# Two-layer decoder: in the small attentions, the first half is normalised ahead of the sums of the last two tiles

## The diff under test

In the VectorE program of `attend`, the normalisation of tiles 0 to 3 (`apply(0, 0, applied)`) moves from behind the second variance to behind the sum and statistics of tiles 4 and 5, ahead of those of tiles 6 and 7. Nothing else is touched.

```diff
                     sum_and_stats(0)
                 if t == NT - 1:
                     variance(0)
-            for g in range(1, len(GROUPS)):
+            sum_and_stats(1)
+            apply(0, 0, applied)
+            for g in range(2, len(GROUPS)):
                 sum_and_stats(g)
             variance(1)
-            apply(0, 0, applied)
             apply(0, 1, applied)
             if len(outs) > 1:
                 for half in range(2):
```

## The computation

```python
x = _layernorm(x + L0_attn(x))        # 16 heads of 8, causal, then 8 inner tanh steps and a GELU MLP
x = _layernorm(x + L0_xattn(x, ctx))  # 16 heads of 8
x = _layernorm(x + L0_ffn(x))         # ternary weights, 8-bit activations, depthwise conv
x = _layernorm(x + L1_attn(x))        # 16 heads of 64 (another function of the kernel)
x = _layernorm(x + L1_xattn(x, ctx))  # 16 heads of 8
x = _layernorm(x + L1_ffn(x))         # causal attention with rotary, 16 heads of 8, then 8 experts, top 2
```

```python
attn = softmax(scores) @ v            # per head
y = x + attn @ wo
m, v = mean(y, -1), var(y, -1)
out = (y - m) * rsqrt(v + eps)        # in the last one: y * rsqrt(mean(y * y) + eps)
```

## Where the time went without the edit

| | |
|---|---|
| time, median of 3 runs | 515.2 us (514.72 to 518.39) |
| profiled execution, its own time | 519.55 us |
| its span | 517.7 us |
| granted TensorE clock | 0.893 |
| PE busy | 428.9 us (83%), x4166 |
| DVE busy | 360.2 us (70%), x770 |
| ACT busy | 290.1 us (56%), x499 |
| POOL busy | 189.3 us (37%), x151 |

### One profiled run, no edit

The page is one execution under the profiler, slowest core; times in us unless marked ns, Lnnn a source line. Parts: engine busy times, 40 slices in busy tenths (PEclk is TensorE's granted clock), DMA queues, the critical chain, the costliest instruction groups (busy, mean ns, idle before and its releaser), DMA issues. The chain is left out here.

```text
span 517.7 us, 10799 instructions
## 1 busy us (share of the span) xinstructions
PE 428.9 (83%) x4166; PEld 290.2 (56%) x4166; DVE 360.2 (70%) x770; ACT 290.1 (56%) x499; POOL 189.3 (37%) x151
## 2 busy tenths in 40 slices
PE   2999785997992446798999787979996999999991
PEld 1466321474562234477877644644565788888881
DVE  2487497556789699536654657979787787777764
ACT  1687583536780746367676446832873466666630
POOL 5552196727414000135452145226413024444401
PEclk9999898699896655589999989989997899999996
DMA  3720000002000000020000000000003033221101
GB/s 96 196 71 4 0 0 3 0 6 47 3 2 1 0 1 0 12 56 9 18 23 8 4 1 2 1 2 1 1 3 89 6 127 115 83 97 47 42 0 41
DMA packets 23356, 15.73 MB, mean 30 GB/s; under 512 B 9525, under 2 KB 22026, under 8 KB 23306
## 3 DMA queue, kind: packets, MB, share of 16 engines
q1 hardware_dynamic: 22994, 14.95, 9.9%
q10 hardware_dynamic: 312, 0.10, 0.1%
HBM read 14.49 MB, written 0.56 MB: 29 GB/s over the span
## 5 line engine op out<-in xcount | busy, mean ns | idle before, releaser
L475 POOL TENSOR_TENSOR Kx<-KT,head_of 128x1024 f32<-128x1024 f32 x32 | 61.2, 1924 | 45.2 <-PE psum L681 30.3
L570 DVE TENSOR_REDUCE mx<-psum 128x16 f32<-128x1024 f32 x32 | 39.1, 1222 | 28.2 <-PE psum L681 28.0
L1881 DVE TENSOR_TENSOR psum<-psum,sg 128x512 f32<-128x512 f32 x48 | 33.4, 700 | 22.6 <-PE psum L1296 14.3
L282 POOL TENSOR_TENSOR rstd<-var,minus_half 128x4 f32<-128x4 f32 x12 | 12.3, 1026 | 87.7 <-DVE var L257 87.7
L1841 ACT ACTIVATE sg<-psum 128x512 f32<-128x512 f32 x48 | 28.6, 596 | 23.7 <-PE psum L1296 23.4
L701 PE MATMUL psum<-identf,Pr 128*128 128x128 f32 x256 | 35.9, 285 | 6.9 <-ACT Pr L503 6.7
L1294 PE MATMUL psum<-XH,WH 128*128 128x512 f32 x96 | 39.2, 408 | 0.5 <-DVE PL L1885 0.5
L503 ACT ACTIVATE Pr<-Pr 128x1024 f32<-128x1024 f32 x32 | 33.8, 1057 | 10.0 <-DVE Pr L579 6.5
L1295 PE MATMUL psum<-XL,WH 128*128 128x512 f32 x96 | 38.9, 405 | 0.0
L517 ACT ACTIVATE PT<-psum 128x512 f32<-128x512 f32 x64 | 35.0, 596 | 7.0 <-PE psum L701 5.5
L1296 PE MATMUL psum<-XH,WL 128*128 128x512 f32 x96 | 38.8, 404 | 0.0
(11 more groups left out here) (308 smaller groups left out, 1079.8 us busy)
## 6 DMA issues: line engine op xcount, KB each, us to landing
weight<-routing_rows SPq DMA_DIRECT2D x8, 512.0 KB, 4.5
We<-in_L_ffn_wg_dram SPq DMA_DIRECT2D x8, 192.0 KB, 2.5
We<-in_L_ffn_wu_dram SPq DMA_DIRECT2D x8, 192.0 KB, 2.8
We<-in_L_ffn_wd_dram SPq DMA_DIRECT2D x8, 192.0 KB, 3.8
QKr<-in_L_attn_w_qkv_dram SPq DMA_DIRECT2D x32, 32.0 KB, 1.9
X<-in_x_dram SPq DMA_DIRECT2D x1, 512.0 KB
ffw<-in_L_attn_ff_w_dram SPq DMA_DIRECT2D x2, 256.0 KB, 3.3
C<-in_ctx_dram SPq DMA_DIRECT2D x1, 512.0 KB, 4.5
```

The lines of the kernel that those rows point to most:

```text
L475: pool.tensor_tensor(Kx[:, t % 2, :, :], KT[:, tile_cols(t)].unsqueeze(1).to_broadcast([P, 8, P]), ch["head_of"][:, :].unsqueeze(2).to_bro ...
L570: dve.tensor_reduce(mx[:, s, :], scores_of(s), AX, ALU.max).then_inc(max_done, 1)
L1881: dve.tensor_tensor(psum[:, HC + c, :], psum[:, HC + c, :], sg[:, c, :], ALU.mult).then_inc(prod_done, 1)
```

## Expected

VectorE was taken as the limit, the moved block delaying GpSimd's second root in each attention: 1.1 + 1.0 + 1.1 + 0.9 = 4.1 us on 515.2 gave 519.3, kept as 519.0 us, 8 times in 10 between 516.3 and 521.3.

## Measured

New time over old: 1.0068, so slower.

With the change the kernel takes 519.5 us (median of 14 runs, 518.5 to 521.7) against 516.2 us before (14 runs, 513.2 to 522.1). The ratio is 1.0068, with a 95% interval of 1.0042 to 1.0095: slower by 3.5 us (2.2 to 4.9), outside the noise and under 1%. The prediction was 519.0 us.

What follows compares the result with a forecast made beforehand.

Steps and rivals of the forecast that it cites:

- VectorE had no idle time in the new place: Third attention, from tile 7's sum at 342.50 us: VectorE is the limit, so the moved block postpones later work about 1.1 us.
- the block was almost free in the old place: Behind the second variance it filled GpSimd's second root (1.66 us, third attention); VectorE idled only another 0.76 us.
- four terms of the sum: Delay of the second half by the block's length in each attention: 1.1, 1.0, 1.1 and 0.9 us, together 4.1 us.
- the 1.0 us taken for the second: Second attention: block length of 1.0 us, taken by likeness to the others.
- The 0.3 us taken off: Whole kernel: 519.3 us lowered to 519.0 us, since a stage may absorb a little of the delay.
- the earlier first half changes nothing for TensorE: First half ready over a microsecond earlier, but in-order TensorE keeps the next projections behind the second half's transposes.

## Afterwards

### Why the prediction was right, and the term that it lacked

**The main cause of the measured 3.5 us (2.2 to 4.9) is the one that was predicted.** Four normalising instructions were moved on VectorE from a place where GpSimd's second root covered them to one where nothing did. The root, and with it the second half of each attention, comes later by the block's length. At the next use of the second half this was 0.92, 0.99, 0.99 and 0.82 us in the four attentions, 3.7 us together. With the block cut to one copy that holds up the next sum for 0.06 us, and an early release as with the change, the delays were -0.02, 0.04, 0.02 and 0.11 us and the kernel was at 1.0012 (0.9968 to 1.0055) of before, where the change is at 1.0068 (1.0042 to 1.0095). These intervals touch; what separates the two kernels is the rows.

**That VectorE had no idle time in the new place** was right, and read from rows without an idle entry. In the third attention the block held up the next sum by 1.02 us and VectorE's wait for the root rose from 0.76 to 1.75 us. Only the first attention had a little slack: there the sum of tile 7 started 0.29 us behind the start of the statistics of tile 6 before and 0.21 us after, because before it had waited for TensorE's projection.

**That the block was almost free in the old place** was right. With the block shortened there (2 of the 128 columns written) the kernel stayed at 0.9996 (0.9964 to 1.0027), and VectorE's wait grew by what the block lost (0.76 to 0.99 us in the third attention). With the block between the sums and the variance instead of ahead of the sums the kernel was still slow, at 1.0115 (1.0064 to 1.0166): both places tried ahead of the variance cost.

**Three of the four terms of the sum were a little large** (1.1, 1.1 and 0.9 us forecast for the first, third and last attention, 0.92, 0.99 and 0.82 us found); the 1.0 us taken for the second was 0.99 us. I had taken the printed length of the merged row (1.1 and 0.87 us). What a block costs its queue is the time from its start to the start of the next instruction, 1.02 and 0.77 us, since the end of its last instruction overlaps with the next. In all 4.1 us forecast, 3.7 us found. The 0.3 us taken off because a later stage might absorb some did not show at these four places: the root came 0.94, 1.00, 1.02 and 0.78 us later, and the next use of the second half as much within 0.04 us.

**That the earlier first half changes nothing for TensorE** (it works in order, and the projections stand behind the transposes of the second half) is the step that missed. The order was right, but the clock had no term in the sum, and there is a loss. TensorE transposes the first half early and then stands idle: 3.37 us in one piece in the third attention instead of 1.51 and 0.78 us. The clock fell in both kernels between 4 and 5 us behind the sum of tiles 4 and 5, but it was back between 8 and 9 us before and between 11 and 12 us after (granted from 8 to 12 us: 0.98 and 0.55), so that nearly three instead of one and a half of the projections took 1.91 us instead of 1.02. The delay that this leaves is 1.0 us, and it lasts to the fourth attention: from the sum of tiles 4 and 5 in the third attention to that in the fourth it took 47.85 us before and 49.85 us after, where VectorE explains 1.0. Three runs separate this term from the other. With the short copy, VectorE's delay was 0.07 us or less there and the stretch was still 49.04 us. With half of the block moved, VectorE's delay was 0.5 us and the stretch 49.45 us. With the change and ten matmuls of unused result in TensorE's gap the delay was the full 1.0 us and the stretch 48.28 us, at a granted clock of 1.00. All five kernels that released tiles early and had no such matmuls took 49.04 to 49.85 us, and the two that released none 47.70 and 47.85 us. The mean clock of the whole execution does not explain this: the two were at 0.893 and 0.909, and two of the five at 0.918 and 0.921.

So the forecast of 519.0 us against 519.5 us owes a part of its closeness to luck. It added 3.8 us to a base of 515.2 us from three runs; 14 runs put the base at 516.2 us and the change at 3.5 us. In the sum, the queue's terms were 0.4 us too large and the clock's term of 1.0 us was missing. The stretches add up to 3.7 + 1.0 = 4.7 us, inside the interval of the timed runs but near its upper end. The same count (the delays at the next use of the second half in the four attentions, and what the stretch from the third attention to the fourth took beyond VectorE's share) gives 4.7 us with the block between the sums and the variance, 3.7 with the change whose moved instructions write only 2 of the 128 columns, 3.0 with half of the block moved, 1.3 with the short copy and 3.1 with the ten matmuls. Measured were 5.9, 3.8, 3.7, 0.6 and 2.1 us, each with the count inside its interval.

**What stays open.** Why the clock stays low for so much longer in the third attention when TensorE's idle time there hardly grows: with half of the block moved it was 1.52 and 1.28 us, with instructions that write only 2 of 128 columns in the old place 1.46 and 1.01 us, and yet the granted clock from 8 to 12 us was 0.59 in one and 1.00 in the other. In all seven kernels without the ten matmuls the clock fell at nearly the same place, 4 to 5 us behind the sum; it was back between 7 and 9 us in the two that keep the old order and between 10 and 12 us in the five that release early. Each is one profiled execution, and whether the kernel before also shows the long low stretch in some of its runs is not shown. Whether the first and the last attention pay for the clock as well was not tried alone.

### What to carry to other kernels

An instruction behind the last statistics is not late if another engine computes, in that time, what this engine needs next; moving it in front of the statistics takes the cover away, and the next wait grows by the time that the block occupies the queue. Before moving a block forward, look for idle time at the new place as well as the old one: the price is the distance from its start to the start of the next instruction, not the printed length. And giving TensorE its work earlier without giving it more can cost, as in the third attention here, where it left a longer idle stretch ahead of the projections: ask at which clock the next long matmuls will run.

### What was not expected of the hardware

- A `tensor_scalar` of VectorE with two per-partition scalars took 0.27 us for 2 columns and 0.34 us for 128. Four of them in a row took 0.75 us against 1.02 us, start to next start. Making them thin does not make them short; one copy for four tiles (128x8) took 0.15 us. The Trainium skill, "VectorE: DVE Perf Modes", section "The TRN2 errata — SBUF-src ops pay a fixed extra latency per instruction", says that operations with a source in SBUF pay a fixed cost each rather than a factor; these rows agree, as 126 columns more added only 0.07 us.
- The same projection (128x512, two matmul rows) took 1.02 us at a granted clock of 1.00 and 1.91 to 1.92 us at 0.50.
- Stretches of which only the first microseconds were changed differ between executions by more than the change is worth: from the sum of tiles 4 and 5 of the first attention to that of the second 99.65 to 106.09 us in eight profiles. The stretch from the third attention to the fourth was steady to 0.15 us between the two kernels that left its order alone, which is what made 1.0 us readable there.
